# Attention blocks of TensorE written out in full, and queries times state on tiles of 64 rows by 32 columns

## The diff under test

PE's loop over the blocks of phase 1 is replaced by a Python loop, so all 32 steps stand in its program. The other engines keep their loops, and so does phase 2. `from_state` splits each product into tiles of 64 contraction rows (two heads) by 32 output rows, with 66 moving columns; `u`, the pair of heads, picks the bank. `context_matmul` and DVE's `context` follow the new order of heads in the two banks.

```diff
                 for u in range(2):
-                    rows = bank[u][:, 0:half_h * HV].rearrange("p (h e) -> p h e", e=HV)
+                    rows = bank[u][:, 0:half_h * HV].rearrange("p (g j e) -> p g j e", g=KC, e=HV)
                     last = dve.tensor_tensor(
-                        ctx_rows[:, u * half_h * HD:(u + 1) * half_h * HD].rearrange("p (h e) -> p h e", e=HD),
-                        rows[:, :, 0:HD],
-                        rden[:, u * half_h:(u + 1) * half_h].unsqueeze(2).broadcast_to((P, half_h, HD)), ALU.mult)
+                        ctx_rows[:].rearrange("p (g j e) -> p g j e", g=KC, e=HD)[:, :, 2 * u:2 * u + 2],
+                        rows[:, :, :, 0:HD],
+                        rden[:, u * half_h:(u + 1) * half_h].rearrange("p (g j) -> p g j", g=KC).unsqueeze(3)
+                        .broadcast_to((P, KC, 2, HD)), ALU.mult)
                 last.then_inc(ctx_ready, 1)
...
                 for g in range(KC):
-                    pe.matmul(bank[g // 2][:, (g % 2) * GV:(g % 2 + 1) * GV], qk[:, parity, g, 0, c * CH:(c + 1) * CH],
-                              state[:, g], start=(g % 2 == 0), stop=False, skip_group_check=True)
+                    for t in range(CH // HD):
+                        for u in range(2):
+                            rows = slice(HD * t, HD * (t + 1))
+                            pair = slice(2 * HD * u, 2 * HD * (u + 1))
+                            pe.matmul(bank[u][rows, g * 2 * HV:(g + 1) * 2 * HV],
+                                      qk[pair, parity, g, 0, c * CH + HD * t:c * CH + HD * (t + 1)],
+                                      state[pair, g, u * 2 * HV:(u + 1) * 2 * HV], start=(g == 0), stop=False,
+                                      skip_group_check=True)
 
             def context_matmul(chunk, parity, c, n):
 
                 g, j = n // HG, n % HG
-                u = n // (H // 2)
-                at_col = (n % (H // 2)) * HV
+                u = j // 2
+                at_col = (g * 2 + j % 2) * HV
                 for t in range(CH // HD):
                     rows = slice(HD * t, HD * (t + 1))
                     last = pe.matmul(bank[u][rows, at_col:at_col + HV], masked[:, g, j, rows],
                                      v_rows[:, parity, c, n * HV:(n + 1) * HV], start=False,
-                                     stop=(n % (H // 2) == H // 2 - 1), skip_group_check=True)
+                                     stop=(g == KC - 1 and j % 2 == 1), skip_group_check=True)
...
-            phase1_blocks(pe, step)
+            for i in range(NB):
+                step(i, i // 2, i % 2, i == 0, i < NB - 2, i < NB - 1)
```

## What the kernel has to compute

```python
h = _layernorm(x) * (1 + ca) + sa
q, k, v = split(h @ w_qkv.T + b_qkv)                  # 16 heads of 32 each
q_prime = jax.nn.elu(q) + 1.0
k_prime = jax.nn.elu(k) + 1.0
kv_cumsum = jnp.cumsum(jnp.einsum('bhtd,bhte->bhtde', k_prime, v), axis=2)
context = jnp.einsum('bhtd,bhtde->bhte', q_prime, kv_cumsum)
norm = jnp.einsum('bhtd,bhtd->bht', q_prime, jnp.cumsum(k_prime, axis=2))
out = context / (norm[..., None] + EPS)
x = x + ga * (out @ w_out.T + b_out)
h = _layernorm(x) * (1 + cb) + sb
x = x + gb * ((_silu(h @ wg.T) * (h @ wu.T)) @ wd.T)
```

## Where the time went without the edit

| | |
|---|---|
| median of 3 runs | 2265.31 us (2263.19 to 2274.51) |
| profiled execution, its own time | 2267.78 us |
| span of its profile | 2266.1 us |
| PE busy | 2173.0 us (96%), 23012 records |
| PE weight loads | 1876.5 us (83%), 23012 records |
| DVE busy | 1188.7 us (52%) |
| ACT busy | 698.4 us (31%) |
| POOL busy | 159.4 us (7%) |
| all instructions | 54214 |
| DMA queue of instructions (q8) | 181 packets, 2.97 MB |
| mean granted PE clock | 0.985 of full speed |

### Profiler output for the unedited kernel

The page is one execution under the profiler, slowest core; times in us unless marked ns, Lnnn a source line. Parts: engine busy times, 40 slices in busy tenths (PEclk is TensorE's granted clock), DMA queues, the critical chain, the costliest instruction groups (busy, mean ns, idle before and its releaser), DMA issues.

```text
span 2266.1 us, 54214 instructions
## 1 busy us (share of the span) xinstructions
PE 2173.0 (96%) x23012; PEld 1876.5 (83%) x23012; DVE 1188.7 (52%) x2407; ACT 698.4 (31%) x1378; POOL 159.4 (7%) x180
## 2 busy tenths in 40 slices
PE   5999999999999999999999999999999999999998
PEld 4888888888888888888878888888888888888887
DVE  6766655665566565566663444434443444444443
ACT  4534333333333333343332222222222222222221
POOL 3210100011110101111010000000000000000000
PEclk9999999999999999999999999999999999999999
DMA  6221111111111111211151111001111001111101
GB/s 228 100 68 44 60 45 59 64 44 64 45 60 45 59 59 50 64 44 60 54 166 37 38 38 37 6 31 37 37 37 37 29 8 37 37 37 37 37 1 38
DMA packets 56641, 117.64 MB, mean 52 GB/s; under 512 B 4352, under 2 KB 4352, under 8 KB 56192
## 3 DMA queue, kind: packets, MB, share of 16 engines
q1 hardware_dynamic: 53840, 105.14, 14.1%
q0 software_dynamic: 2608, 9.44, 1.2%
HBM read 81.01 MB, written 33.56 MB: 51 GB/s over the span
## 4 chain that ended last, share of the span: by engine, by line
PE 93%; DVE 3%; issue 3%; ACT 0%; DMA 0%; POOL 0%; SPq 0%; DVEq 0%; ACTq 0%
PE bank L1259 31%; PE bank L1017 17%; PE bank L1268 15%; PE bank L1025 8%; PE bank L1092 8%; PE bank L1068 3%; PE bank L1048 3%; PE bank L1058 2%; PE bank L1034 1%; PE bank L1006 1%; PE bank L1087 1%; PE bank L1247 1%; PE bank L1078 1%; DVE qk L665 1%; DMA stage_m<-in_wmod_t 0%
## 5 line engine op out<-in xcount | busy, mean ns | idle before, releaser
L940 DVE TENSOR_TENSOR hid<-bank,sil 128x512 f32<-128x512 f32 x192 | 132.8, 692 | 584.8 <-ACT sil L608 584.8
L608 ACT ACTIVATE sil<-bank 128x512 f32<-128x512 f32 x192 | 114.8, 598 | 772.1 <-PE bank L1259 772.1
L1017 PE MATMUL bank<-hh,wqkv_h 128*128 128x256 f32 x1024 | 307.4, 300 | 5.8 <-DVE hl L660 4.3
L1017 PE MATMUL bank<-hl,wqkv_h 128*128 128x256 f32 x1024 | 299.5, 292 | 1.4 <-issue 1.4
L1259 PE MATMUL bank<-g_h,wg 128*128 128x512 f32 x768 | 300.5, 391 | 0.2 <-issue 0.2
L1268 PE MATMUL bank<-wd,hid_h 128*128 128x512 f32 x768 | 300.5, 391 | 0.2 <-DVE hid_l L945 0.2
L1017 PE MATMUL bank<-hh,wqkv_l 128*128 128x256 f32 x1024 | 299.2, 292 | 0.0
L1268 PE MATMUL bank<-wd,hid_l 128*128 128x512 f32 x768 | 299.0, 389 | 0.0
L1259 PE MATMUL bank<-g_h,wu 128*128 128x512 f32 x768 | 299.0, 389 | 0.0
L1259 PE MATMUL bank<-g_l,wg 128*128 128x512 f32 x768 | 298.9, 389 | 0.0
L1259 PE MATMUL bank<-g_l,wu 128*128 128x512 f32 x768 | 298.8, 389 | 0.0
(11 more groups left out here) (126 smaller groups left out, 3351.8 us busy)
## 6 DMA issues: line engine op xcount, KB each, us to landing
xb<-in_x SPq DMA_DIRECT2D x32, 512.0 KB, 4.6
xres<-in_x SPq DMA_DIRECT2D x64, 256.0 KB, 3.5
x_dram<-xres SPq DMA_DIRECT2D x64, 256.0 KB, 2.5
x1b<-x_dram SPq DMA_DIRECT2D x16, 1024.0 KB, 7.9
out_x<-y SPq DMA_DIRECT2D x15, 1024.0 KB, 5.2
piece<-in_w_ffn SPq DMA_DIRECT2D x32, 288.0 KB, 3.3
stage_m<-in_wmod_t SPq DMA_DIRECT2D x6, 1024.0 KB, 8.2
wg<-in_w_ffn POOLq DMA_DIRECT2D x1, 3072.0 KB, 15.0
```

The costliest lines, as they stand in the source:

```text
L608: act.activation(sil[:, k % 2], bank[4 + 2 * (k % 2)][:], ACT.Silu, scale=W_SCALE)\
L940: dve.tensor_tensor(hid[:, k % 2], bank[5 + 2 * (k % 2)][:], sil[:, k % 2], ALU.mult)\
L1017: last = pe.matmul((bank_b, bank_c)[g % 2][:, s * TB:(s + 1) * TB], ws[q][:, k, s * C + g * P:s * C + (g + 1) * P], hs[q][:, k], start=(r ...
```

## On the chip

Change in run time: +1.9%.

| | before | after |
|---|---|---|
| median | 2265.77 us (2263.19 to 2274.51, 4 runs) | 2310.61 us (2306.63 to 2313.5, 4 runs) |
| ratio | | 1.0189, 95% interval 1.0171 to 1.0206 |
| span of the profile | 2266.1 us | 2311.8 us |
| all instructions | 54214 | 61045 |
| PE matmul records | 23012 | 26596 |

The kernel became slower by 1.9%. PE is busy for the same time, so the 46 us of span are idle time. It is again idle time for which the profile has no releaser. L1075 is the masked product times values, L1085 the update of state, L1063 queries times state.

The account below looks back on a forecast made before the run. The prediction took TensorE, busy for 96% of the span, as the bound. It summed 2265 - 38 (jumps) - 22 (product with state) + 16 (more code stops) = 2221 us, range 2190 to 2247 us.

Parts of the forecast that it names:

- The jump of the loop costs 38 us, and they go.: PE's stops before the scores (22.4 us) and the turn of the context (15.6 us), 13 each, vanish with the loop's jump.
- Queries times state saves 22 us.: In the product with state, 32 small matmuls replace 4 large ones, saving about 0.35 us a chunk over 64 chunks.
- Half of the 64 chunks stop for 0.9 us, the present mean: 29 us in place of 13, 16 us lost.: PE runs out of code more often in the longer run of small instructions: 29 us where 13.3 us are now.
- VectorE's new views stay off the path.: VectorE's new views have the same number of elements, so they add nothing to the time.
- The way to slower.: Straight-line code starves PE 2.1 us in every chunk, 134 us in place of 13, ending near 2326 us; slower had chance 0.04.

## Looking back

### Why the prediction was wrong

The prediction said 2221 us, from 2190 to 2247; the time is 2310.61 us, 1.9% above the 2265.77 us before. The main cause: PE's program comes in blocks of 256 instructions (its stops lie 512, 768 or 1280 instructions apart), and the 32 small matmuls that replace 4 large ones in each chunk lengthen a run of very short instructions by 112 (56 matmul records and their 56 loads). PE uses such a run up faster than blocks arrive: at each of its 56 stops it goes on 1.2 to 1.6 us after a 16 KB packet of its program has landed. Its idle time without a releaser is 99.9 us, where it is 29.6 us with the same written-out program and the large matmuls. With the large matmuls and 28 cheap ones added, so that only the number of instructions is that of the tiles, it is 100.3 us; that kernel took 2360.71 us, 29 us of it the added matmuls themselves.

- **The jump of the loop costs 38 us, and they go.** Right: the stops before the scores and before the turn of the context, 38.0 us, are gone. The trace of the kernel before bears out the reading as missing code: PE stopped twice behind each of the 13 jumps, always 31 and 89 instructions after the branch, and went on 1.1 to 2.0 us after a packet of its program had landed. With the blocks written out alone the kernel took 2218.23 us, 1.9% less than before. The prediction took less from it than it gives: idle time fell by only 23 us in all (52.9 to 29.6 us), as stops elsewhere grew by 15 us, but the granted clock rose from 0.985 to 0.996, which is about 25 us of the 53 us of span.
- **Queries times state saves 22 us.** Right in kind, mis-sized: the estimate was 0.55 to 0.8 us a chunk, with the lower end called likelier, and the sum took about 0.64 us (0.35 us saved); a chunk takes 0.79 us, so 13 us are saved. The small tiles come at 12.3 ns a record (0.79 us for 64), near the slower of the two rates the estimate had.
- **Half of the 64 chunks stop for 0.9 us, the present mean: 29 us in place of 13, 16 us lost.** This is the step that failed. The mechanism was right and both numbers were too small: 56 stops of 1.8 us, 99.9 us, where the kernel before had 14.9 us apart from its jumps. That is 85 us lost where the sum had 16. Taking the mean of the kernel before was the fault, since a stop ends when the next block is there, about 3.3 us after the one before began, while the stretch it must outlast became denser. From the program written out with the large matmuls, the tiles cost 92 us (2218.23 to 2310.61): 70 us more idle time, 33 us more by the granted clock (0.996 to 0.982, an upper estimate), less the 13 us saved. That makes 90 us, beside 98 us between the two profiled executions; the other 8 us are not placed.
- **The clock was not in the sum.** It was put at nothing without a reason. Behind a stop of 1.70 us the granted clock is 0.51 for 3.2 us, and PE runs 18 matmul records where it runs 27 at full clock. By upper estimates the kernel after lacks 42 us by it, the kernel before 34 us, and the one written out alone 9 us.
- **VectorE's new views stay off the path.** Right: VectorE (DVE) is busy for 1189.7 us where it was 1188.7 us, and PE's longest wait for it in the attention is 1.8 us.
- **The way to slower.** The prediction's case for a slower kernel, a stop of 2.1 us in each of the 64 chunks, was a shortage of code as well, and its time of 2326 us is near the measured one. But that nearness is partly luck: there were 56 stops of 1.8 us, the low clock was left out, and it named straight-line code as the reason. With the loop kept and the tiles alone the kernel took 2345.94 us: the tiles are short of code in a loop too, and writing out helps.

The sum with measured terms, from before: 2265.8 - 38.0 (jumps) + 85.0 (other idle time, 14.9 to 99.9 us) - 13 (product) + 8 (clock) = 2308 us, beside 2310.6 us measured. The least sure term is the clock's, since not every microsecond at the lower level costs half.

Two doses of the cause agree. With queries times state on tiles of 64 by 64, 16 matmuls a chunk, idle time was 64.5 us and the time 2251.65 us, between the 29.6 and 2218.23 us of 4 matmuls and the 99.9 and 2310.61 us of 32. With the long matmuls of the projections placed between the groups of small ones, the same instructions left 21.4 us idle; the time was 2294.57 us all the same, because each such insertion cost about 0.3 us where small tiles and the full array follow each other.

The 3.3 us from the start of one block to that of the next can be read from the trace, in medians over the 56 stops: 0.9 us until the packet of 16 KB starts, 1.0 us in which it moves, 1.4 us until PE goes on. Why some packets start later, by 3.3 and 3.7 us at the two longest stops, and whether other transfers delay them, stays open.

### What to carry to other kernels

Count instructions as well as columns when a large matmul is to be cut into tiles: a run of several hundred very short instructions on PE uses up blocks of 256 faster than they come, and the stop shows as idle time that nothing released, at distances of a multiple of 256. Writing out a long loop body helped here (2265.8 to 2218.2 us); judge it alone, since the two halves of this change had opposite signs, -47 and +92 us. Long matmuls placed inside a dense run take the stops away, but each insertion cost about 0.3 us here; fewer and larger pieces would pay that less often, which was not tried.

### What the runs showed of the hardware

- From the start of one block of PE's program to the start of the next, where PE had to wait for it: 3.3 us in the median, 44 of 56 between 2.9 and 3.7 us.
- A packet of 16 KB of PE's program takes 1.0 us in the median, and PE goes on 1.2 to 1.6 us after its end, at all 56 stops.
- The jump of a long loop back to its start: 2.9 us without work (38.0 us in 13 jumps), in two stops, 31 and 89 instructions behind the branch. The Trainium skill, "Runtime: NRT & Kernel Launch", section "Instruction fetch mechanics", says that a taken branch out of the blocks at hand forces a fetch; the stops that went with the loop agree.
- Kernels with more stops had a lower granted clock: the written-out kernel with few stops had a granted clock of 0.996, those with 100 us or more of stops 0.977 to 0.982.
- Queries times state is faster on 16 tiles of 64 by 64 (0.63 us a chunk) than on 32 of 64 by 32 (0.79 us), and slowest as 4 full matmuls (0.99 us).
- A group of full-array matmuls put between groups of small tiles: about 0.3 us more, none of it shown as idle time.
